# Edge counts in three fields of eight bits, and another order of moves and roots in a graph layer

### What does this kernel compute?

```python
# layer 1, per node and head: softmax over its outgoing edges (src -> dst)
aw = einsum('ehf,ehf->eh', q[src], k[dst]);  e = exp(aw - segment_max(aw, src)[src])
out = segment_sum((e / segment_sum(e, src)[src])[:, :, None] * v[dst], src)
...
# layer 3
h = x * rsqrt(clip(segment_sum(ones, src), 1))[:, None]
agg = segment_sum(h[src], dst)
h = (agg * rsqrt(clip(segment_sum(ones, dst), 1))[:, None]) @ W + b
h = gelu(layernorm(h) * gamma + beta)
x = x + h          # x in front is layer-normed before each layer
```

### Which lines change?

Sources are divided into three thirds of 418 nodes instead of two halves of 625, with weights 1, 2^8 and 2^16. The accumulating bank alternates with the block. The unpacking has three operations. Two comparisons, a reduction and a factor join the test that decides between the window path and the general one (a general path in halves remains). In the third layer ScalarE's copies of turned rows (`move_next`) stand at other places of the loop, and GpSimd issues each row's root two instead of four row blocks behind the gathers.

```diff
+THIRD, FIELD = 418, 8
+MOVED_AT = {4: (0,), 5: (1,), 6: (2, 3), 7: (4, 5), 8: (6,), 9: (7, 8)}
...
-            def count_tile(k, first, last):
-                pe.matmul(bank(0, P, 512), oh_dst[:, k, :], oh_src[:, k, 0:512], start=first, stop=last,
-                          skip_group_check=True)
-                return pe.matmul(bank(1, P, HALF - 512), oh_dst[:, k, :], oh_src[:, k, 512:HALF],
-                                 start=first, stop=last, skip_group_check=True)
+            def count_tile(b, k, first, last):
+                return pe.matmul(bank(b % 2, P, THIRD), oh_dst[:, k, :], oh_src[:, k, 0:THIRD], start=first,
+                                 stop=last, skip_group_check=True)
...
                 if first == 0:
-                    above_zero(pe, S("packed_out"), b)
+                    above_zero(pe, S("packed_out"), b - 1)
...
-            pe.wait_ge(S("span_step"), 8)
+            pe.wait_ge(S("span_step"), 12)
...
-                act.activation(packed, ps[0:P, 0:HALF], ACT.Copy).then_inc(S("packed_out"), 1)
+                act.activation(packed[:, 0:THIRD], bank(b % 2, P, THIRD), ACT.Copy).then_inc(S("packed_out"), 1)
...
                 hidden_gelu(j)
                 if j < C:
                     move_aggregate(2, j)
-                if j > 4:
-                    move_next(j - 5)
-            for j in range(T - 5, T):
+                for i in MOVED_AT.get(j, ()):
+                    move_next(i)
+            for j in range(T - 1, T):
                 move_next(j)
...
-            for i in range(T + 4):
-                if i > 3:
-                    n = i - 4
+            for i in range(T + 2):
+                if i > 1:
+                    n = i - 2
                     rstd_tile(S("ln_stat"), 2 * T + n + 1, n, inv_out[:, n:n + 1], S("ln_rstd"))
...
-            step(dve.tensor_scalar(spans[:, 7:8], spans[:, 4:5], float(WIN - 1), None, ALU.is_le), 8)
+            step(dve.tensor_copy(span_next[:, 0:2, :].rearrange("p k (q r) -> p k r q", r=2),
+                                 bank(4, T, 320).rearrange("p (k r q) -> p k r q", k=2, r=2)), 8)
+            dve.tensor_tensor(span_next[:, 2, 0:ET - 1], span_next[:, 0, 1:ET], span_next[:, 1, 0:ET - 1], ALU.is_ge)\
+               .then_inc(S("span_step"), 1)
+            step(dve.tensor_tensor(span_next[:, 3, 0:ET - 2], span_next[:, 0, 2:ET], span_next[:, 1, 0:ET - 2],
+                                   ALU.is_gt), 10)
+            step(dve.tensor_reduce(spans[:, 5:6], span_next[:, 2:4, :].rearrange("p k t -> p (k t)"), X_AXIS,
+                                   ALU.min), 11)
+            step(dve.tensor_scalar(spans[:, 7:8], spans[:, 4:5], float(WIN - 1), spans[:, 5:6], ALU.is_le,
+                                   ALU.mult), 12)
...
-                dve.tensor_scalar(unpacked[:, 0:HALF], packed, 2 ** SHIFT - 1, None, ALU.bitwise_and)
-                dve.tensor_scalar(unpacked[:, HALF:N], packed, SHIFT, None, ALU.logical_shift_right)\
-                   .then_inc(S("unpacked_out"), 1)
+                three = packed[:, 0:THIRD]
+                dve.tensor_scalar(unpacked[:, 0:THIRD], three, 2 ** FIELD - 1, None, ALU.bitwise_and)
+                dve.tensor_scalar(unpacked[:, THIRD:2 * THIRD], three, FIELD, 2 ** FIELD - 1,
+                                  ALU.logical_shift_right, ALU.bitwise_and)
+                dve.tensor_scalar(unpacked[:, 2 * THIRD:N], packed[:, 0:N - 2 * THIRD], 2 * FIELD, None,
+                                  ALU.logical_shift_right).then_inc(S("unpacked_out"), 1)
...
-            def hot_tile(slot, w):
+            def hot_tile(slot, w, hot_of, width):
                 dve.tensor_scalar(oh_dst[:, slot, :], iota_dst, win[:, 0, w:w + 1], None, ALU.is_equal)
-                return dve.tensor_scalar(oh_src[:, slot, :], iota_src, win[:, 1, w:w + 1], win[:, 2, w:w + 1],
-                                         ALU.is_equal, ALU.mult)
+                return dve.tensor_scalar(hot_of[:, slot, 0:width], iota_src[:, 0:width], win[:, 1, w:w + 1],
+                                         win[:, 2, w:w + 1], ALU.is_equal, ALU.mult)
```

More of the change, by code:

```diff
@@ L40 @@
 assert E == EP * ET and N == P * T and MT0 % LANES == 0 and MT1 % LANES == 0
-assert WIN * EP < 2 ** SHIFT and GEN_WIN * EP < 2 ** SHIFT and ET % GEN_WIN == 0
+assert 2 * EP < 2 ** FIELD and 2 * THIRD < N <= 3 * THIRD and GEN_WIN * EP < 2 ** SHIFT and ET % GEN_WIN == 0
 PIECES = ((0, 512), (512, 1024), (1024, N))
@@ L110, in gnn_moe_kernel @@
         OT = [R_W[:, 4 * N + P * b:4 * N + P * b + P] for b in range(2)]
-        oh_src = R_B[0:EP, 10000:10000 + SLOTS * HALF // 2].bitcast(BF16).rearrange("p (g n) -> p g n", g=SLOTS)
+        oh_src = R_B[0:EP, 10000:10000 + SLOTS * 210].bitcast(BF16).rearrange("p (g n) -> p g n", g=SLOTS)
+        oh_half = R_B[0:EP, 10000:10000 + GROUP * 313].bitcast(BF16).rearrange("p (g n) -> p g n", g=GROUP)
         oh_dst = R_B[0:EP, 12500:12500 + SLOTS * P // 2].bitcast(BF16).rearrange("p (g n) -> p g n", g=SLOTS)
@@ L116, in gnn_moe_kernel @@
         raw_idx = R_B[0:80, 13400:13900].bitcast(I32).rearrange("p (k e) -> p k e", k=2)
-        idx_f = R_B[0:80, 13900:14650].rearrange("p (k e) -> p k e", k=3)
-        src_f = R_B[0:80, 14650:14900]
-        upper = R_B[0:80, 14900:15150]
+        idx_f = R_B[0:80, 13900:14400].rearrange("p (k e) -> p k e", k=2)
         span_diag = R_B[0:80, 15150:15470].rearrange("p (k q) -> p k q", k=4)
@@ L125, in gnn_moe_kernel @@
         stage = [R_A[0:P, o:o + N].rearrange("p (i n) -> p i n", i=T) for o in (5650, 3150)]
-        idxT = R_B[0:EP, 16300:16300 + 3 * ET].rearrange("p (k t) -> p k t", k=3)
-        win = R_B[0:EP, 16800:16800 + 3 * GEN_WIN].rearrange("p (k t) -> p k t", k=3)
+        idxT = R_B[0:EP, 11700:11700 + 5 * ET].rearrange("p (k t) -> p k t", k=5)
+        span_next = R_B[0:T, 16300:16300 + 4 * ET].rearrange("p (k t) -> p k t", k=4)
+        win = R_B[0:EP, 14400:14400 + 3 * GEN_WIN].rearrange("p (k t) -> p k t", k=3)
         zero_rows = R_B[:, 17000:17512]
@@ L227, in gnn_moe_kernel @@
         names = """x_in edges_in w_in wq_in wg_in consts zero_made zeros_out
-            idx_step idx_turned span_step diag_made span_sums ctl_sums ctl_ready
+            idx_step halves_made idx_turned span_step diag_made span_sums ctl_sums ctl_ready
             win_made hot slots_free gen_win gen_hot gen_free gen_step
@@ L264, in _ @@
         def _(sp):
-            sp.dma_start(raw_idx[:, 0, :], dst.rearrange("(q e) -> q e", q=80)).then_inc(S("edges_in"), 16)
-            sp.dma_start(raw_idx[:, 1, :], src.rearrange("(q e) -> q e", q=80)).then_inc(S("edges_in"), 16)
+            sp.dma_start(raw_idx[:, 1, :], dst.rearrange("(q e) -> q e", q=80)).then_inc(S("edges_in"), 16)
+            sp.dma_start(raw_idx[:, 0, :], src.rearrange("(q e) -> q e", q=80)).then_inc(S("edges_in"), 16)
             x_rows = x.rearrange("(i p) d -> p i d", p=P)
@@ L424, in _ @@
             pe.wait_ge(S("consts"), 1)
-            pe.wait_ge(S("idx_step"), 5)
-            for k in range(3):
+            pe.wait_ge(S("idx_step"), 2)
+            for k in range(2):
                 for r in range(2):
@@ L434, in _, with count_halves @@
                       start=True, stop=True).then_inc(S("span_sums"), 1)
-            def count_tile(k, first, last):
-                pe.matmul(bank(0, P, 512), oh_dst[:, k, :], oh_src[:, k, 0:512], start=first, stop=last,
+            def count_tile(b, k, first, last):
+                return pe.matmul(bank(b % 2, P, THIRD), oh_dst[:, k, :], oh_src[:, k, 0:THIRD], start=first,
+                                 stop=last, skip_group_check=True)
+            def count_halves(k, first, last):
+                pe.matmul(bank(0, P, 512), oh_dst[:, k, :], oh_half[:, k, 0:512], start=first, stop=last,
                           skip_group_check=True)
-                return pe.matmul(bank(1, P, HALF - 512), oh_dst[:, k, :], oh_src[:, k, 512:HALF],
+                return pe.matmul(bank(1, P, HALF - 512), oh_dst[:, k, :], oh_half[:, k, 512:HALF],
                                  start=first, stop=last, skip_group_check=True)
@@ L491, in window_part @@
                     pe.wait_ge(S("hot"), n + 1)
-                    count_tile(n % SLOTS, k == 0, k == WIN - 1).then_inc(S("slots_free"), 1)
+                    count_tile(b, n % SLOTS, k == 0, k == WIN - 1).then_inc(S("slots_free"), 1)
             def general_group(g0, first=False, last=False):
@@ L497, in general_group @@
                     pe.wait_ge(S("gen_hot"), g0 + k + 1)
-                    count_tile(k, first and k == 0, last and k == GROUP - 1).then_inc(S("gen_free"), 1)
+                    count_halves(k, first and k == 0, last and k == GROUP - 1).then_inc(S("gen_free"), 1)
             for i in range(5):
@@ L1115, in _ @@
                       allow_small_or_imprecise_dtypes=True)
+            pool.memset(span_next, 1.0)
             link(pool.iota(spans[:, 0:2], [[P, 2]], base=0, channel_multiplier=P,
@@ L1242, in _ @@
```

(42 more changed lines are left out.)

### Where does the old version spend its time?

One profiled execution on the slowest core, in us unless ns is written; L12 is line 12 of the kernel. 1 busy time (PEld: TensorE's weight loads), 2 busy tenths in 40 slices (PEclk: granted clock), 3 DMA queues, 4 the chain that ended last, 5 costly groups with the idle time before them and its releaser, 6 DMA issues.

```text
span 1014.1 us, 16149 instructions
## 1 busy us (share of the span) xinstructions
PE 873.2 (86%) x5248; PEld 584.9 (58%) x5249; DVE 586.1 (58%) x1808; ACT 371.5 (37%) x673; POOL 195.7 (19%) x379
## 2 busy tenths in 40 slices
PE   6989999989999999999992799999299998608980
PEld 3555555536777777777772577776144474606650
DVE  6488889328878787776763255555361168620112
ACT  1233433436665656566650333333000211203430
POOL 5000000000022101221015122221670045340004
PEclk9999999989999999999996799999599999557995
DMA  8649899972121143011038345531433403033327
GB/s 246 235 123 220 252 223 242 247 183 76 49 74 46 30 145 110 22 47 33 15 109 286 119 147 178 171 105 63 114 111 80 136 6 119 1 96 122 119 76 202
DMA packets 89633, 126.20 MB, mean 124 GB/s; under 512 B 39688, under 2 KB 49064, under 8 KB 89294
## 3 DMA queue, kind: packets, MB, share of 16 engines
q1 hardware_dynamic: 76110, 109.71, 36.7%
q0 software_dynamic: 13440, 15.43, 5.7%
HBM read 64.31 MB, written 60.75 MB: 123 GB/s over the span
## 4 chain that ended last, share of the span: by engine, by line
PE 76%; DVE 7%; issue 5%; POOL 4%; DMA 3%; ACT 3%; DVEq 0%; SPq 0%; POOLq 0%; ACTq 0%
PE ps L730 11%; PE ps L603 9%; PE ps L632 9%; PE ps L794 9%; PE ps L614 7%; PE ps L476 6%; PE ps L720 5%; PE ps L438 5%; PE ps L481 3%; PE ps L737 2%; PE ps L819 2%; PE ps L714 1%; DVE R_A L1425 1%; POOL slots_d L1220 1%; PE ps L669 1%
## 5 line engine op out<-in xcount | busy, mean ns | idle before, releaser
L730 PE MATMUL ps<-R_B,R_A 128*128 x432 | 128.8, 442 | 1.3 <-ACT R_A L1014 0.8
L966 ACT ACTIVATE R_A<-R_A,neg_max 125x1250 f32<-125x1250 f32 x80 | 106.6, 1332 | 56.4 <-DVE neg_max L1425 56.4
L1425 DVE CUSTOM_DVE_ANT_0 R_A<-ps,R_B,neg_max 125x417 f32<-125x417 f32 (+1 forms) x160 | 97.7, 648 | 32.3 <-PE ps L603 32.3
L603 PE MATMUL ps<-R_B 64*125 64x417 f32 (+1 forms) x480 | 108.1, 550 | 3.1 <-issue 1.6
L632 PEld LDWEIGHTS ps<-R_W,XN 125*64 125x64 f32 x1600 | 85.3, 136 | 23.9 <-issue 23.8
L614 PE MATMUL ps<-ident,R_A 125*125 125x125 f32 x800 | 98.7, 278 | 0.0
L614 PEld LDWEIGHTS ps<-ident,R_A 125*125 125x125 f32 x800 | 94.9, 188 | 1.5 <-DVE R_W L1432 0.7
L632 PE MATMUL ps<-R_W,XN 125*64 125x125 f32 x1600 | 94.7, 272 | 0.8 <-DVE counted L1479 0.8
L730 PEld LDWEIGHTS ps<-R_B,R_A 128*128 128x128 f32 x432 | 79.8, 195 | 22.7 <-issue 14.9
L1334 DVE TENSOR_SCALAR R_B<-R_B 125x625 bf16<-125x625 uint16 x200 | 87.7, 438 | 0.0
L973 ACT ACTIVATE R_W<-ps 125x500 f32<-125x500 f32 x120 | 66.1, 585 | 51.1 <-PE ps L614 51.1
(11 more groups left out here) (245 smaller groups left out, 1313.6 us busy)
## 6 DMA issues: line engine op xcount, KB each, us to landing
slots_d<-R_B SPq DMA_DIRECT2D x9, 2304.0 KB, 11.2
R_B<-in_L_ffn_w_dram SPq DMA_DIRECT2D x28, 512.0 KB, 7.0
R_A<-slots_d SPq DMA_DIRECT2D x42, 256.0 KB, 2.7
slots_d<-R_A SPq DMA_DIRECT2D x27, 256.0 KB, 2.0
counts_d<-R_A SPq DMA_DIRECT2D x10, 546.9 KB
logs_d<-R_B SPq DMA_DIRECT2D x10, 546.9 KB
R_B<-logs_d SPq DMA_DIRECT2D x10, 546.9 KB
R_B<-counts_d SPq DMA_DIRECT2D x10, 546.9 KB
```

Of the source, the lines that this page charges most:

```text
L603: pe.matmul(bank(2 * h + g % 2, P, z - a), QT[r:r + DH, j, i * P:i * P + P], KT[r:r + DH, j, a:z], start=True, stop=True).then_inc(S("s_ma ...
L730: ins = pe.matmul(bank(b, TM, width), lhs[:, c * TM:c * TM + TM], flat[:, bass.ds(e * (n * width) + c * width, width)], start=c == 0, stop ...
L966: act.activation(SC[u % 2][h], SC[u % 2][h], ACT.Exp, bias=neg_max[:, 2 * (u % 2) + h:2 * (u % 2) + h + 1], scale=-1.0, accum_out=den[:, 2 ...
L1425: dve.tensor_tensor_reduce(SC[u % 2][h][:, a:z], bank(2 * h + g % 2, P, z - a), LNB[i % 2][:, a:z], -1.0, least if t else 3.0e38, ALU.add, ...
```

### How fast was the old version?

| what | before |
|---|---|
| median of 3 runs | 1013.81 us (1011.84 to 1015.75) |
| the profiled execution's own time | 1015.82 us |
| its span | 1014.1 us |
| PE busy (share of the span) | 873.2 us (86%) |
| DVE busy | 586.1 us (58%) |
| ACT busy | 371.5 us (37%) |
| POOL busy | 195.7 us (19%) |
| mean granted TensorE clock | 0.927 of full speed |

### Faster or slower?

New time over old: 0.9846, so faster.

| | before | after |
|---|---|---|
| median | 1013.76 us (1011.84 to 1015.75, 4 runs) | 997.50 us (995.42 to 998.75, 4 runs) |
| span of the profiled execution | 1014.1 us | 996.3 us |
| mean granted clock | 0.927 | 0.925 |

The ratio is 0.9846, 95% interval 0.9818 to 0.9874: 1.3 to 1.8% faster, 16.3 us by the medians. In the profile TensorE's busy time falls from 873.2 to 850.6 us, VectorE's only from 586.1 to 579.3.

A forecast was written before the change was run, and what follows sets the result against it. The counting stage, with TensorE, VectorE and nearly full DMA queues, was taken as the bound for the larger half of the change. 1013.8 - 11 (counting) - 3.5 (moves) + 1 (roots) = 1000.3 us; predicted 1000.5, range 993 to 1007.5.

The forecast's parts named there:

- The counting stage is faster because TensorE multiplies fewer columns per edge tile: Counting stage: TensorE drops 207 of 625 columns per tile, 17 us of its work at most; 11 us gain counted in all.
- Each block was to gain 1.1 us: Counting stage: gain counted per block, given the wait for logarithms and stores plus zero fills needing nearly 14 of 15 us.
- VectorE's row was to save 0.08 us a tile: Counting stage: VectorE's wide one-hot row gets shorter by 0.08 us per edge tile, 16 us in all, overlapping TensorE's saving.
- The stores and zero fills need nearly a block's time: Counting stage: DMA work takes nearly 14 of a block's 15 us; in the slower case none of the 11 us arrives.
- The moves of turned rows gain 3.5 us: End of the graph layer: with the last five rows' moves earlier, only the last row's sequence remains, gaining about 3.5 us.
- The nearer roots cost 1 us net: Graph layer: earlier roots free the first row 0.6 us sooner but delay the third row's gather, costing some 1 us net.
- The sum: Whole kernel: 1013.8 less 11 for counting and 3.5 for moves, plus 1 for roots, gives 1000.3 us.

### Why was the prediction right?

**The counting stage is faster because TensorE multiplies fewer columns per edge tile: predicted 11 us, right.** This is the main cause of the result. With the fields alone the kernel was 13.4 us (10.3 to 16.5) faster than the kernel before beside it; with 188 of the 207 saved columns given back to TensorE, it took 1004.4 us where the same kernel with 418 columns and wide VectorE rows took 997.3 beside it, and eight blocks (from the first to the ninth store of counts) took 118.1 us instead of 111.5. It was given back as two more products for each tile. Over three traces of each kind, the five value projections that end the stage begin at 190.3 us with two fields and at 178.4 with three, 11.9 us earlier.

**Each block was to gain 1.1 us, less than its columns: right in size, partly by luck.** The 1.1 came from the wait for the logarithms and from a queue that needs nearly 14 of a block's 15 us, and the queue turned out not to pace the block (below). In blocks at full clock the gain is 1.2 to 2.1 us. A block's first tiles follow VectorE, the others wait ready while TensorE projects. The changed kernel's timeline of TensorE:

```profile
108.48 3.07 PE L440 MATMUL ps<-R_B 125*125 125x418 bf16 x7 [0.40 <-DVE R_B L1356]
111.38 3.60 PE L483 MATMUL ps<-XT,R_W 128*128 128x512 f32 x8
114.82 1.41 PE L440 MATMUL ps<-R_B 125*125 125x418 bf16 x7
116.07 1.25 PE L456 MATMUL ps<-ident,R_A 125*125 125x125 f32 x10
117.15 3.60 PE L483 MATMUL ps<-XT,R_W 128*128 128x512 f32 x8
120.59 1.23 PE L440 MATMUL ps<-R_B 125*125 125x418 bf16 x6
```

Seven tiles take 3.07 us when VectorE delivers them and 1.41 when they lie ready. So 13 of 20 tiles save 0.1 us each (0.274 to 0.18), and seven save only what VectorE saves. The pause of 0.40 us in front of the block was 0.19 us before: VectorE's next tiles wait for ScalarE's logarithms, and that wait hardly moved. From VectorE's timeline of the changed kernel:

```profile
105.79 1.46 DVE L1351 SCALAR_TENSOR_TENSOR R_B<-R_B 125x1250 f32<-125x1250 f32 x1 [1.60 <-ACT R_B L899]
107.42 0.24 DVE L1361 TENSOR_SCALAR R_B<-R_B,tile_off 125x20 f32 x1 [0.16 <-issue]
107.56 0.18 DVE L1362 COPY R_B<-R_B 125x40 f32 x1
```

The waits of VectorE for those logarithms add up to 20.7 us before and 20.5 after.

**The granted clock during the counting: not in the prediction.** With 418 columns TensorE is busy 101.0 of the 112.5 us of eight blocks, and its mean granted clock over them is 0.94 (0.93 to 0.95 in four traces). With 625 columns it is busy 113.3 of 120.9 us at 0.99, and it is at 0.99 again with the 188 columns given back. What such a fall costs shows in the second block, which ran at both levels with the same counting code, first in the changed kernel, then in the changed kernel with the old order of moves and roots:

```profile
75.24:90.53 15.29, 14.36 (x57) 8.81 (x56) 12.50 (x48) 5.74 (x10) 0.00 (x0) 0.89 0.97 255
```

```profile
73.82:87.61 13.79, 12.66 (x57) 7.95 (x56) 12.47 (x49) 5.74 (x10) 0.00 (x0) 1.00 0.94 263
```

The block is 1.5 us longer at a mean clock of 0.89, so part of what the columns save is given back to the clock. The other low stretches lie in blocks of which no pair of traces with the same code shows both levels. Two of them, the sixth and the seventh, gained only 0.5 to 0.6 us each over the kernel before, and with the 188 columns given back, at full clock, they took 13.4 us, where the changed kernel took 13.6 and 13.4 at 0.87. How much the clock costs in all is open.

**VectorE's row was to save 0.08 us a tile: mis-sized.** It saves 0.052 (438 to 386 ns), 10.4 us in all instead of 16. The slope was drawn between two different forms, one with one operation and 125 columns, one with two and 625; between 625 and 418 columns of the same form it is 0.25 ns per column, not 0.37. By the Trainium skill ("VectorE: DVE Perf Modes", sections Specifications and The perf-mode tier table) such an operation on bf16 in SBUF runs in the 4x mode at 0.96 GHz, from which 0.26 ns per element is an estimate; the trace agrees with 0.25. It hardly touched the sum, since VectorE's part counts only for the first tiles: with wide VectorE rows put back into the changed kernel eight blocks took 4.2 us more, about 1.5 of them in one block with a longer stretch at half clock.

**The stores and zero fills need nearly a block's time: a warning that did not come true.** I took them into account when I counted 1.1 us per block. The window that I named for it (DMA share 1.01 in 175 to 200 us) is no measure of a block; over 62.5 to 187 us the stores and fills took 90% of the DMA engines' time, some 13.6 us of each 15.1. With the zero fills issued one block ahead, eight blocks took 120.70 us instead of 120.86 before, and 110.62 instead of 111.37 to 112.52 after the change: the queue does not pace them. It has become the last to arrive at one place, the first scores, where VectorE now waits for the loaded logarithms (18.7 us of idle time that ended with that transfer, where TensorE had ended it before); TensorE projects values meanwhile.

**The moves of turned rows gain 3.5 us: right in kind, 3.0 by the traces.** The stretch from the start of the aggregation to the last routing took 148.2, 148.9 and 148.1 us with the old places and 145.0, 145.4, 145.4, 145.5 and 145.5 with the new. TensorE waits for the last rows, as predicted, instead of turning five in a row:

```profile
855.75 1.09 PE L571 MATMUL ps<-ident,R_B 125*128 125x125 f32 x4 [3.06 <-DVE R_B L1711]
856.64 1.69 PE L560 MATMUL ps<-gate_w,XT 128*125 128x6 f32 x8
859.19 1.10 PE L571 MATMUL ps<-ident,R_B 125*128 125x125 f32 x4 [0.87 <-DVE R_B L1711]
860.08 3.37 PE L560 MATMUL ps<-gate_w,XT 128*125 128x6 f32 x16
```

**The nearer roots cost 1 us net: this step failed.** They gain about 0.8. From the last copy on VectorE before it, the aggregation starts after 17.3, 16.9 and 17.5 us with the old order and after 16.5, 16.2, 16.5, 16.2 and 16.1 with the new, and the 160 products after it take 71.1 to 71.9 us in all eight. The two together come to 88.6 us with the old order and 87.8 with the new. I had the third row block's gather, now issued behind the first block's root, cost more than the earlier start gains. The gather is late indeed: VectorE waits for it before it norms the second row block, which is ready only at 723.8 us, 8.9 us after TensorE's start. From VectorE's timeline of the changed kernel:

```profile
720.89 1.54 DVE L1665 SCALAR_TENSOR_TENSOR X<-R_A,gates,X 125x512 f32<-125x512 f32 x2 [6.06 <-DMA R_A<-slots_d,slot]
722.46 0.69 DVE L1269 BATCH_NORM_STATS2 stats<-X 125x6 f32<-125x512 f32 x1
723.19 0.18 DVE L1270 BATCH_NORM_AGGREGATE mv<-stats 125x2 f32<-125x6 f32 x1
723.29 0.52 DVE L1672 TENSOR_SCALAR R_B<-X,mv,rstd 125x512 f32<-125x512 f32 x1
```

But TensorE comes out of 17 us of idling at half its clock (windows of the changed kernel, the granted clock stands before the DMA share):

```profile
715.00:718.00 3.00, 3.00 (x4) 1.41 (x5) 0.00 (x0) 0.00 (x0) 2.58 (x5) 0.50 0.42 99
718.00:721.00 3.00, 3.00 (x5) 1.08 (x4) 0.11 (x1) 0.00 (x0) 2.02 (x2) 0.63 0.41 107
721.00:724.00 3.00, 3.00 (x8) 1.33 (x7) 2.70 (x5) 0.00 (x0) 0.45 (x2) 1.00 0.46 142
```

From 714.93 to 721.0 us it does what takes about 3.4 us at full clock (3.07 at 0.50 and 3.00 at 0.63: 1.5 and 1.9); the first block's 7 us of work so end near 724.6 by this estimate, after the second block is there. By the Trainium skill ("TensorE: Matmul & The Clock Gate", section What's actually happening) an idle TensorE is gated to 1.2 GHz; the trace agrees, with 0.50 after the pause.

In the changed kernel with wide VectorE rows the clock rose sooner after the start (0.88 in 718 to 721 us), and there the predicted wait shows. TensorE's timeline:

```profile
715.84 8.54 PE L801 MATMUL ps<-XT,R_B 125*128 125x512 f32 x16 [16.80 <-issue]
725.45 20.87 PE L801 MATMUL ps<-XT,R_B 125*128 125x512 f32 x48 [1.07 <-DVE R_B L1672]
```

TensorE stands still for 1.07 us before the second block, but it has spent less time at half clock, and the pause and the 160 products together take 87.8 us here too. What failed is thus the net cost: the late gather is real, but in four traces the half clock covered it, and in the fifth the wait took the place of time at half clock.

**The sum: 1000.3 us predicted, 997.5 measured.** The roots' sign explains 1.8 of the 2.8 us and the stage's 11.9 instead of 11 another 0.9; the moves' 3.0 instead of 3.5 takes 0.5 back. In the profiled pair some 4 us more seem to be gained behind the counting stage, but they belong to one fall of the clock in the profile of before (35.3 us from the last value projections to the attention's steady part, against 31.2 in two other traces of the same counting code). One thing stays open: timed alone, moves and roots gave 0.9 us (3.2 less to 1.4 more), less than the 3.8 that their stretches show. The executions of one kernel differ by 10 us, and no trace shows a place where the rest would be given back.

### What carries over to other kernels?

When two engines work in a chain, ask for each item whether it is made while the consumer waits or lies ready: columns saved on TensorE counted in full for the 13 tiles that lay ready and not for the seven that it waited for. A difference between two profiled executions of different code is not the change's until a second trace of each agrees; here a clock dip of 4 us in one profile looked like part of the gain. An engine that gets less to do may also be granted less clock, as here 0.94 instead of 0.99 over the counting, which takes part of the saving back. And a consumer that has just been idle may work at half clock, which can hide a late delivery.

### What did the runs show of the hardware that was not expected?

Executions of the kernel before on one chip ran from 1006.3 us at a mean granted clock of 0.937 to 1016.2 us at 0.927: the scatter follows the clock, and is wider than every part of this change except the fields.

In one of three profiles with the same counting code a pause of 0.78 us and another of 1.57 us on TensorE, after 17 us of steady products, were followed by a stretch at a granted clock of 0.50 (210 to 215 us); in the two others, with pauses of 0.78 and about 0.5 us, it stayed at 1.00.

Narrower products on a nearly full TensorE went with a lower granted clock: 0.93 to 0.95 over eight blocks in four traces with 418 columns per tile, 0.99 in the four with 606 or 625.
